# A graph network in one launch: penalties of the last hop moved, the last span's sums written out, a 0/1 matrix made two steps sooner

**Profile.** The page is one execution under the profiler, slowest core; times in us unless marked ns, Lnnn a source line. Parts: engine busy times, 40 slices in busy tenths (PEclk is TensorE's granted clock), DMA queues, the critical chain, the costliest instruction groups (busy, mean ns, idle before and its releaser), DMA issues. The chain is left out here.

```text
span 5866.2 us, 71953 instructions
## 1 busy us (share of the span) xinstructions
PE 4567.6 (78%) x19052; PEld 2542.5 (43%) x19053; DVE 3923.2 (67%) x4741; ACT 1962.1 (33%) x3451; POOL 2975.7 (51%) x3001
## 2 busy tenths in 40 slices
PE   5988777998027777897888888777888877887776
PEld 3444444544002222354555554444545544544454
DVE  7988774036999999525666666666665666666666
ACT  0112220022248888323333332333332233333333
POOL 5777772010000000007777775577777737777772
PEclk9999999998569999999999999999999999999998
DMA  2355667975341111468888885688887748888882
GB/s 78 113 155 173 190 189 259 317 263 197 103 153 59 55 55 55 138 233 250 255 255 254 252 257 154 195 258 253 255 260 245 238 122 257 254 257 251 257 257 73
DMA packets 756297, 1157.59 MB, mean 197 GB/s; under 512 B 82426, under 2 KB 599598, under 8 KB 748884
## 3 DMA queue, kind: packets, MB, share of 16 engines
q1 hardware_dynamic: 647076, 901.62, 46.2%
q0 software_dynamic: 109104, 254.60, 16.2%
HBM read 750.04 MB, written 405.88 MB: 197 GB/s over the span
## 5 line engine op out<-in xcount | busy, mean ns | idle before, releaser
L1651 POOL DMA_INDIRECT gathered<-P,src_cols x2268 | 2174.2, 959 | 713.6 <-issue 661.4
L1798 DVE TENSOR_TENSOR_SCAN running<-pen_rows,running,ps 128x512 f32<-128x512 bf16 x1170 | 1434.0, 1267 | 1026.9 <-PE ps L1712 1015.2
L1851 ACT COPY run_rows<-ps 128x512 f32<-128x512 f32 x1176 | 631.4, 589 | 1993.3 <-PE ps L1664 1981.1
L1701 PE MATMUL ps<-span_counts,powers 128*128 128x448 f32 x2100 | 910.2, 557 | 0.0
L1175 PE MATMUL ps<-gat_share,gat_message 128*32 128x400 f32 x1600 | 557.5, 502 | 382.6 <-ACT gat_message L1112 382.6
L319 POOL DMA_INDIRECT blocks_fetched<-unit_rows,step_block_index x496 | 638.4, 1287 | 210.7 <-issue 131.4
L1712 PE MATMUL ps<-ident,gathered 128*128 128x128 f32 x2268 | 368.5, 287 | 416.2 <-DMA gathered<-P,src_cols 415.8
L1670 PE MATMUL ps<-picks,powers 128*128 128x512 f32 x1050 | 581.6, 637 | 118.7 <-DVE picks L1778 96.7
L1664 PE MATMUL ps<-ident,running 128*128 128x128 f32 x4704 | 649.3, 284 | 25.6 <-DVE running L1798 25.6
L1701 PEld LDWEIGHTS ps<-span_counts,powers 128*128 128x128 f32 x2100 | 417.5, 200 | 473.0 <-issue 473.0
L1712 PEld LDWEIGHTS ps<-ident,gathered 128*128 128x128 f32 x2268 | 272.7, 145 | 721.1 <-DMA gathered<-P,src_cols 555.7
(11 more groups left out here) (312 smaller groups left out, 5496.9 us busy)
## 6 DMA issues: line engine op xcount, KB each, us to landing
extremes<-run_rows SPq DMA_DIRECT2D x588, 512.0 KB
pen_rows<-pens SPq DMA_DIRECT2D x294, 512.0 KB, 6.2
span_counts<-C SPq DMA_DIRECT2D x525, 224.0 KB, 4.4
ring<-A_blocks SPq DMA_DIRECT2D x112, 800.0 KB, 4.8
C<-stage_c SPq DMA_DIRECT2D x25, 1600.0 KB
A_blocks<-stage_a SPq DMA_DIRECT2D x25, 1600.0 KB, 12.4
ring<-C SPq DMA_DIRECT2D x25, 1600.0 KB, 7.5
ring<-C SPq DMA_DIRECT2D x25, 1562.5 KB, 6.5
```

What stands on the lines that cost most here:

```text
L1651: pool.indirect_dma_start(out=got[:, step % GU, q, :], out_offset=None, in_=st["P"], in_offset=bass.IndirectOffsetOnAxis(ap=st["src_cols"] ...
L1701: last = pe.matmul(ps[:, SUM + i, 0:SPAN], powers[:, u % 2, i, :], counts[:, u, :], start=start, stop=isinstance(turn, int) and turn == TU ...
L1798: last = dve.tensor_tensor_scan(run[:, u % 2, i, :], pen[:, half, i, u % 2 * EI:(u % 2 + 1) * EI], ps[:, PICK if is_made(turn, u) else IN ...
L1851: act.copy(rows[:, u, :, i, :], ps[:, back_bank(u % 2, i), :].rearrange("p (q f) -> p q f", f=FEAT)).then_inc(s_rows.sem, 1)
```

**Timings so far.**

| what | value |
|---|---|
| time, median of 3 runs (lowest, highest) | 5858.82 us (5857.35, 5873.88) |
| profiled execution: its own time, its span | 5868.02 us, 5866.2 us |
| busy: TensorE, VectorE, GpSimd, ScalarE | 78%, 67%, 51%, 33% |
| mean granted TensorE clock | 0.933 |
| gathers of the loop (L1651) | 2268 at 959 ns; idle before them 713.6 us, of which 661.4 us "issue" |
| scans (L1798) | 1170 at 1267 ns; idle before them 1026.9 us, mostly for L1712 |
| maxima of the hop (L1027) | 300, 350.3 us busy; idle before them 85.5 us, 65.4 us of it for penalties (L926) |

**Computes.**

```python
# block 0: three hops
for _ in range(3):
    emb = segment_sum(edge_weight[:, None] * emb[dst], src)   # edge_index = stack([src, dst])
    acc = acc + emb
x = layernorm(x + acc / 4)

# block 1: attention
Wh = x @ W.T + b
e = leaky_relu((Wh @ att_src.T)[src] + (Wh @ att_dst.T)[dst], 0.2)
e = e - max(e)                                 # the largest over all edges: the "maxima" below

# block 3: three layers like this (loops added to src and dst)
msg = concat([h[src], h[dst]]) @ Mw.T + Mb
deg, s1, s2 = segment_sum(1, dst), segment_sum(msg, dst), segment_sum(msg * msg, dst)
mx, mn = segment_max(msg, dst), segment_min(msg, dst)
var = relu(s2 / deg - (s1 / deg) ** 2); std = sqrt(var + 1e-30)
agg = concat([mx, mn, std, var])
u = concat([h, agg, agg * logd / 4, agg * 4 / logd]) @ Uw.T + Ub
# batch norm of u, a mix, a residual, a layer norm, elu
```

**Modification.** Three edits. In the last hop ScalarE makes the penalties of tiles 40 to 45 ahead of the last part's copies out of PSUM, and those of 46 to 49 ahead of its work in the first four follow steps; three wide ones are made at steps 6 and 7 and behind the last. VectorE's scalings are put between the maxima of tiles 46 to 49. In the layers, the last span is no part of the hardware loop: its 28 steps are written out, its 25 node tiles are summed in the first 20 of them, and its variance, deviation, products and update are done in the steps behind, not in `leave_layer`. The row of ids and the first 0/1 matrix of the next span are loaded and made at step 26 of the span, not at step 0 of the next.

```diff
 # ScalarE, last hop
-                for part, ahead in enumerate((0, 22, 40)):
+                for part, ahead in enumerate((0, 22)):
                     while u < ahead:
                         penalise(u)
                         u += 1
                     leaves(part)
                     for s in range(PARTS[part][1] - PARTS[part][0] + 4):
                         follow(part, s)
-                        if u < EARLY:
-                            penalise(u)
-                            u += 1
+                        penalise(u)
+                        u += 1
+                while u < EARLY - SLOTS:
+                    penalise(u)
+                    u += 1
+                leaves(2)
+                for s in range(PARTS[2][1] - PARTS[2][0] + 4):
+                    if s < SLOTS or s in (6, 7):
+                        penalise(u)
+                        u += 1
+                    follow(2, s)
+                penalise(u)
 # VectorE, last hop
-                scaled_behind = {21: 1, 22: 2, 41: 3, 42: 4, 43: 5, 44: 6, 45: 7}
+                scaled_behind = {(21, 3): 1, (22, 3): 2, (46, 1): 3, (47, 1): 4, (48, 1): 5, (49, 1): 6, (49, 3): 7}
-                    if u in scaled_behind:
-                        scale(scaled_behind[u])
+                        if (u, h) in scaled_behind:
+                            scale(scaled_behind[u, h])
 # every engine, the loop of a layer
         span(0)
-        with eng.Fori(1, SPANS) as s:
+        with eng.Fori(1, SPANS - 1) as s:
             span(s)
+        for t in range(TURNS):
+            for u in range(GU):
+                body(SPANS - 1, t, u, (SPANS - 1) * (TURNS * GU) + t * GU + u)
+    LAST_SUM = 4 * NT // 5 - 1
+    def tiles_of(span, turn, u):
+        if is_last(span):
+            i = turn * GU + u
+            lo, hi = ((5 * x + 2) // 4 for x in (i, i + 1))
+            return [(n, n % GU, n == 0, n == NT - 1) for n in range(lo, min(hi, NT))]
+        if isinstance(turn, int) and turn == TURNS - 1 and u > 0:
+            return []
+        return [(turn * GU + u, u, isinstance(turn, int) and turn == 0 and u == 0, isinstance(turn, int) and turn == TURNS - 1)]
+    def behind_sums(span, turn, u):
+        if is_last(span):
+            return max(turn * GU + u - LAST_SUM, 0)
+        return u if isinstance(turn, int) and turn == TURNS - 1 else 0
 # VectorE: the first 0/1 matrix, and the work on a span
-            if isinstance(turn, int) and turn == 0 and u == 0:
-                dve.wait_ge(s_row.sem, s_row.at(16 * (span + 1)))
+            if step_is(step, 0):
+                dve.wait_ge(s_row.sem, s_row.at(16))
                 mark(0, 0)
...
+            elif u == 2:
+                dve.wait_ge(s_row.sem, s_row.at(16 * (span + 2)))
+                mark(0, 0)
...
+            elif behind == 5:
+                take_scaled(span, TAKEN * SPANS - 4)
+            elif behind == 6:
+                take_plain(span, TAKEN * SPANS - 4)
 # leave_layer
         turn_ends(0)
-        tail["products"]()
...
         extremes(0)
-        tail["update"]()
```

More of the change, by code:

```diff
@@ L976, in _ @@
                 act.copy(wh[:, 16 * HD:NT * HD], ps[:, 7, 0:(NT - 16) * HD])
-                while u < len(PARTS) * NT:
+                for u in range(u + 1, len(PARTS) * NT):
                     penalise(u)
-                    u += 1
             @block.vector
@@ L1591, in gathered_step, with step_is @@
         return step % (TURNS * GU) != MADE
+    def step_is(step, n):
+        return isinstance(step, int) and step == n
     def is_made(turn, u):
@@ L1627, in steps, with is_last, slot_loads @@
         span(0)
-        with eng.Fori(1, SPANS) as s:
+        with eng.Fori(1, SPANS - 1) as s:
             span(s)
-    def has_sum(turn, u):
-        return not (isinstance(turn, int) and turn == TURNS - 1 and u > 0)
+        for t in range(TURNS):
+            for u in range(GU):
+                body(SPANS - 1, t, u, (SPANS - 1) * (TURNS * GU) + t * GU + u)
+    LAST_SUM = 4 * NT // 5 - 1
+    def is_last(span):
+        return isinstance(span, int) and span == SPANS - 1
+    def tiles_of(span, turn, u):
[10 more added lines that the diff above has]
+        return u if isinstance(turn, int) and turn == TURNS - 1 else 0
     def over_span(buf, span):
         return buf[:, bass.ds(span * SPAN, SPAN)]
-    def slot_loads(span, turn, u):
-        return span * (TURNS if u == 0 else TURNS - 1) + turn + 1
+    def slot_loads(span, turn, n, slot):
+        return span * (TURNS if slot == 0 else TURNS - 1) + (n // GU if isinstance(n, int) else turn) + 1
     @block.gpsimd
@@ L1665, in turn_back, with pick @@
             last.then_inc(s_back.sem, 1)
-        def pick(span, turn, u):
-            n = turn * GU + u
+        def pick(span, n, slot, start, stop):
             pe.wait_ge(s_pick.sem, s_pick.at(span * NT + n + 1))
-            return pe.matmul(ps[:, PICK, 0:EI], powers[:, u % 2, 0, :], picks[:, u % 2, :], start=first(n), stop=isinstance(turn, int) and n == NT - 1)
+            return pe.matmul(ps[:, PICK, 0:EI], powers[:, slot % 2, 0, :], picks[:, slot % 2, :], start=start, stop=stop)
         def products(bank, terms):
@@ L1689, in work @@
         def work(span, turn, u, step):
[L1690 to L1694, removed]
+            for n, slot, start, stop in tiles_of(span, turn, u):
+                pe.wait_ge(s_cnt[slot].sem, s_cnt[slot].at(slot_loads(span, turn, n, slot) * 16))
+                pe.wait_ge(s_pow.sem, s_pow.at(span * NT + n + 1))
                 if start and not first(span):
                     pe.wait_ge(s_span.sem, s_span.at(TAKEN * (span - 1) + 3))
-                if not (isinstance(turn, int) and turn == TURNS - 1):
-                    pick(span, turn, u)
+                if not stop:
+                    pick(span, n, slot, start, False)
                 for i in range(2):
-                    last = pe.matmul(ps[:, SUM + i, 0:SPAN], powers[:, u % 2, i, :], counts[:, u, :], start=start,
-                                     stop=isinstance(turn, int) and turn == TURNS - 1)
+                    last = pe.matmul(ps[:, SUM + i, 0:SPAN], powers[:, slot % 2, i, :], counts[:, slot, :], start=start, stop=stop)
                 last.then_inc(s_sum.sem, 1)
             if is_made(turn, u):
-                pick(span, TURNS - 1, 0).then_inc(s_turn.sem, 1)
+                pick(span, NT - 1, (NT - 1) % GU, False, True).then_inc(s_turn.sem, 1)
             else:
@@ L1715, in work @@
                 turn_back(step - 1, (u - 1) % 2)
-            if not has_sum(turn, u) and not first(span):
-                if u == 2:
+            behind = behind_sums(span, turn, u)
+            if not first(span):
+                if behind == 2:
                     pe.wait_ge(s_span.sem, s_span.at(TAKEN * span - 1))
                     scaled_products(span - 1)
-                elif u == 3:
+                elif behind == 3:
                     pe.wait_ge(s_span.sem, s_span.at(TAKEN * span))
                     plain_products(span - 1)
+                elif behind == 5:
+                    scaled_products(span)
+                elif behind == 6:
+                    pe.wait_ge(s_span.sem, s_span.at(TAKEN * SPANS - 3))
+                    plain_products(span)
         pe.wait_ge(entered_act.sem, entered_act.at(0))
@@ L1727, in _ @@
         turn_back(GSTEPS - 1, 1)
[L1729 to L1733, removed]
     @block.vector
@@ L1781, in scan @@
             half = u // 2
-            if isinstance(turn, int) and turn == 0 and u == 0:
-                dve.wait_ge(s_row.sem, s_row.at(16 * (span + 1)))
+            if step_is(step, 0):
+                dve.wait_ge(s_row.sem, s_row.at(16))
                 mark(0, 0)
-            if has_sum(turn, u) and not (isinstance(turn, int) and turn == TURNS - 1):
+            if is_last(span):
+                i = turn * GU + u + 1
+                for n, slot, start, stop in tiles_of(span, i // GU, i % GU):
+                    dve.wait_ge(s_sum.sem, s_sum.at(span * NT + n - 1))
+                    mark(n, n % 2)
+            elif not (isinstance(turn, int) and turn == TURNS - 1):
                 mark(turn * GU + u + 1, (u + 1) % 2)
+            elif u == 2:
+                dve.wait_ge(s_row.sem, s_row.at(16 * (span + 2)))
+                mark(0, 0)
             if u % 2 == 0:
@@ L1800, in scan @@
             last.then_inc(s_scan.sem, 1)
[L1801 to L1810, removed]
+            behind = behind_sums(span, turn, u)
+            if behind == 1:
+                read_sums(span)
+            elif behind == 2:
+                if not first(span):
+                    take_scaled(span - 1, TAKEN * span - 1)
+            elif behind == 3:
+                if not first(span):
+                    take_plain(span - 1, TAKEN * span - 1)
+                variance(span)
+            elif behind == 5:
+                take_scaled(span, TAKEN * SPANS - 4)
+            elif behind == 6:
+                take_plain(span, TAKEN * SPANS - 4)
```

(34 more changed lines are left out.)

**Outcome.** Faster: a run takes 1.2% less time than it did.

The kernel after takes 5790.49 us (median of 4 runs, 5784.75 to 5798.53), the kernel before 5861.82 us beside it (5857.35 to 5873.88). The ratio is 0.9877 with a 95% interval of 0.9862 to 0.9891, which is 64 to 81 us less. The profiled execution took 5794.27 us, with a span of 5792.5 us against 5866.2 us: 73.7 us less.

What follows compares the result with a forecast made beforehand. The prediction took VectorE, or the chain through it, to set both the last hop and the layer ends. Terms 34 + 27 + 3 - 3 = 61 us gave 5798 us, range 5775 to 5828.

Steps and rivals of the forecast that it cites:

- The hop: Last hop: idle 20 us filled and 4 us off each of four or five follow steps; gain 34 us, estimated.
- the wide tiles follow back to back: Last hop, VectorE: the 25 wide tiles, 8.3 us each, run without a break until 1685.
- the end moves with the start of tile 50: Last hop: the end shifts with tile 50's start, about 1476.9 in the kernel before.
- tile 50 would start with the last copy of `a_dst`: Last hop: copies done near 1440, tiles 46 to 49 already finished, tile 50 starting there.
- an idle stretch of 20 us on VectorE would be filled: Before the hop's last part: making tiles 40 to 45 while the sums still run fills VectorE's idle 20 us.
- 4 us off each step: Hop's follow steps: scaling no longer waits behind a penalty and four maxima, 4 us off each of four or five steps.
- The layers' ends: Behind each layer's last scan: without the last span's work the first product starts near 5750; 9 us per layer, 27 in all.
- The span starts: At 18 boundaries TensorE waits about 5 us for the first 0/1 matrix, mostly hidden behind gathers; gain 3 us.
- GpSimd issues its gathers nearly without a break: Span starts: gathers of 959 ns plus 0.3 us each, four per step, hide TensorE's wait; only 3 us gained.
- The cost of the denser steps: Last span: 25 tiles in 20 steps, TensorE has slack below 5.0 us, about 1 us lost per layer, 3 in all.

**Why the prediction was right in its sum and wrong in its terms.**

The forecast was 61 us less, the measurement 71 us less (64 to 81). The main cause is the last hop: with that edit alone the kernel took 5821.5 us against 5862.9 us, 41 us less (28 to 48), because the first of the 25 wide tiles (tile 50) started at 1435.9 us and not at 1476.9 us, and VectorE works through these tiles without a break.

**The hop, forecast 34 us, measured 39 to 41 us.** The step from "the wide tiles follow back to back" to "the end moves with the start of tile 50" held: their start moved by 39.2 us and their end by 39.2 us. So did the step that tile 50 would start with the last copy of `a_dst`, near 1440 us: the copy ended at 1437.55 us and the tile started at 1437.68 us. The forecast gave two grounds for the gain, of very different worth. That an idle stretch of 20 us on VectorE would be filled was worth about 5 us: with the early penalties left out, VectorE idled 15 us there, and the kernel was still 36 us faster (5827.2 us). What bound were the copies of `a_dst`, one chain through three engines, and the queue of ScalarE. In the chain, a scaling had waited for a penalty and four maxima that did not feed it; the five scalings lay 11.0 us apart before (1402.7 to 1446.8 us) and 5.9 us apart after (1398.2 to 1421.8 us). The forecast said 4 us off each step; it was 5.1 us. Against a kernel that only had its wide penalties moved, the kernel with the shorter chain and without the early penalties started tile 50 26 us sooner. The rest came from four penalties that had stood in ScalarE's queue behind copies of `a_src`, which they do not need: moved ahead alone, they gave 12 us (6 to 21), of which the start of tile 50 shows 9.9 us. The forecast had no term for them.

**The layers' ends, forecast 27 us, measured 8.5 us in the traces.** The forecast looked behind the last scan alone, and there it was right: the first product of the extremes started 6.6 us behind the scan's end, where it had been 14.6 us (means of three layers), 8.0 us less for 9 forecast. The step that failed is that this work vanishes. It was moved to steps 24 and 25, ahead of the last three scans, so the last scan ended 17.1 us behind the issue of the last gather, where it had been 11.9 us: 5.2 of 8.0 us were given back. With the products and the update put back behind the last scan and all else as after, the scan ended 10.4 us behind the gather, which shows that it is they that delay it. Another 2.6 us went behind the first product, where TensorE's clock was low for longer (see the last section). The last span written out alone gave 9 us (4 to 15).

**The span starts, forecast 3 us, measured 16 us (9 to 23; 18 us by the medians) when timed alone.** This step failed, the other way round: "GpSimd issues its gathers nearly without a break", so the wait is hidden. Nearly was not enough. Four gathers at 1.25 us from issue to issue make the 5.0 us of a step, so GpSimd set the pace of the loop, and each pause of it was lost. The page before already had 52.2 us of idle time ahead of the gathers that was not "issue". The pauses of 2.2 to 5.5 us (from issue to issue) stood at the fifth step of a span, where a gather needs the slot that TensorE frees late; at other spans the same gather waited next to nothing (0.48 us in one of them). With the matrix made sooner and nothing else, the pauses were gone, and the gathers of the three layers took 2857.6 us. They took 2872.5 to 2875.0 us in three kernels with the layers of before, which is 16 us more on average, and 2884.5 us in the trace of the kernel before, which had longer pauses than those. The Trainium skill, page "DMA: Bandwidth & Descriptors", section "SWDGE vs HWDGE vs iDMA", says that for DMAs issued from GpSimd its cores compute the descriptors in software. No run here shows that work; what the traces show is that each gather holds GpSimd for 944 to 947 ns (median).

**The cost of the denser steps, forecast 3 us.** None was left: at step 20 of the last span, behind the 25 summed tiles, the scan started 4.6, 3.3 and 3.8 us behind the issue of its last gather in the three layers, against 4.2, 5.3 and 4.9 us before. In between it had fallen behind (11.6 us at step 9 of the first layer, against 7.0 us), but caught up.

So the right total had one term right and slightly small (the hop, by 5 to 7 us), one that was too large by 18 us (the layers' ends), and one too small by about 13 us (the span starts), with a cost of 3 us that did not come. Timed alone, the three edits gave 41, 18 and 9 us by their medians, 68 of the 71 us. The range held because these errors went against each other, and that is luck.

**What to carry to other kernels.**

Look for what releases the first instruction of the long unbroken stretch, not for the largest idle time of its engine: filling 15 us of idle time gave about 5 us, and taking foreign work out of a chain through three engines gave some 25 us. Where one engine's issue rate sets a loop's pace, add up every wait of it that is not its own gap, over all iterations, since one boundary looked at can be the mild one. When work is moved from behind a loop into its last steps, ask what in those steps is now late: here 5 of 8 us came back. Before a difference of one pair of traces is believed, look at the same stretch in kernels that did not change it: here it varied by 12 us.

**What the runs showed of the hardware.**

At the end of the third layer TensorE's clock fell for a few microseconds, just when the moved products ran. Busy time of each engine in four stretches of the kernel after (in each stretch, after its length: TensorE, its weight loads, VectorE, ScalarE, GpSimd, the granted clock, the DMA share and GB/s):

```profile
5648.00:5655.00 7.00, 7.00 (x32) 4.30 (x31) 4.60 (x6) 1.07 (x2) 5.48 (x6) 1.00 0.75 223
5655.00:5661.00 6.00, 1.66 (x14) 1.18 (x11) 5.76 (x8) 1.63 (x3) 4.47 (x5) 0.94 0.32 80
5661.00:5667.00 6.00, 5.98 (x14) 3.79 (x15) 2.45 (x2) 1.07 (x2) 4.43 (x7) 0.50 0.96 210
5667.00:5675.00 8.00, 8.00 (x33) 4.66 (x32) 4.96 (x6) 1.07 (x2) 6.14 (x9) 1.00 0.68 231
```

TensorE was busy for 1.66 of 6 us, waiting for scans, and in the next 6 us it was granted 0.50, the lower of its two levels (1.2 GHz). A pair of products then took 1.70 us, where it took 0.92 us at full clock:

```profile
5664.27 1.70 PE L1708 MATMUL ps<-span_var,layer_w 128*128 128x448 f32 x2
...
5667.92 0.92 PE L1708 MATMUL ps<-span_var,layer_w 128*128 128x448 f32 x2
```

Three pairs ran so (they start 1.4 to 1.5 us apart, at full clock 0.75 us), and VectorE waited 3.82 us for them. About 2 us of that wait are the clock, an estimate from these distances.

Where the products of the last span had stood, ahead of the first product of the extremes, TensorE's clock is low now. Layer 1 in the kernel after (the first product starts at 3558.82 us), then in the kernel before (it starts at 3612.88 us):

```profile
3547.00:3551.00 4.00, 1.86 (x16) 1.39 (x13) 3.87 (x4) 1.66 (x4) 3.09 (x5) 0.97 0.70 210
3551.00:3561.00 10.00, 7.59 (x27) 6.05 (x28) 3.39 (x5) 1.56 (x4) 4.54 (x7) 0.50 0.61 189
```

```profile
3605.00:3613.00 8.00, 8.00 (x29) 4.42 (x28) 2.75 (x5) 0.00 (x0) 3.81 (x4) 1.00 0.33 95
```

The kernel before kept TensorE busy for all of the 8 us with those products; in the kernel after it had been busy for 1.86 of 4 us when the clock fell. The first products of the extremes ran at the lower clock: the longest of them took 1061 ns, where none took over 595 ns before, and all of them together 102.1 us, where it was 99.7 us. The kernel with only the last span written out has the same 102.1 us and 1061 ns, the kernel with the products put back behind the last scan 99.7 us. These 2.4 us are nearly all of the 2.6 us by which everything behind the first products became longer.
